# Moving the zero fill of two DRAM buffers from ScalarE's DMA queue, during step 1, to SyncE's, right after the expert weights are stored

### What is the reference?

```python
def _L0_xattn_ref(...):
    txt_proj = jnp.einsum('btd,de->bte', textual_features, Ws)
    feat_proj = jnp.einsum('bfd,de->bfe', features, W)
    h = jnp.tanh(txt_proj[:, None, :, :] + feat_proj[:, :, None, :] + b[None, None, :, :][..., 0, :])
    rho = jnp.einsum('bftd,d->bft', h, w[:, 0])
    ...
def _L1_ffn_ref(...):
    topk_idx, tw = _route(x, router_w, bias)
    ...
    y = jnp.einsum('etf,efd->etd', jax.nn.silu(h) * u, down_w)
    routed = jnp.einsum('etd,te->td', y, combine)
    sh = jax.nn.silu(x @ sh_gate_w) * (x @ sh_up_w) @ sh_down_w
    return (routed + sh).reshape(hidden_states.shape)

x = x + jnp.tanh(g_xattn[0]) * _L0_xattn_ref(_layernorm(x, axis=-1), ...)
x = x + jnp.tanh(g_ffn[0]) * _L0_ffn_ref(_layernorm(x, axis=-1), ...)
x = x + jnp.tanh(g_xattn[1]) * _L1_xattn_ref(_layernorm(x, axis=-1), ...)
x = x + jnp.tanh(g_ffn[1]) * _L1_ffn_ref(_layernorm(x, axis=-1), ...)
```

### Which lines change?

The two DMAs that fill `xs_rows` with zeros leave ScalarE's program, where they stood at slots 0 and 24 of step 1. SyncE now issues both, one after the other, after it has waited for all stores of the split `down` weights and before its first slot, and so ahead of the first reload of `w_scan`. Data, sizes and what waits for the fills are unchanged.

```diff
@@ -546,6 +546,12 @@
             for n in range(4):
                 sp.wait_ge(down_stored[n], 16 * len(range(n, EX, 4)))
+
+            sp.wait_ge(consts, 11)
+            zeros = peakT[2 * 32:P, :].unsqueeze(1)
+            for rows in xs_dram:
+                sp.dma_start(rows.rearrange("(n p) c -> p n c", p=P // 2),
+                             zeros.to_broadcast([P // 2, ROWS_G // (P // 2), 2 * D])).then_inc(zero_filled, 16)
 
             def load_w(dst, m, loaded):
 
@@ -1131,11 +1137,6 @@
 
             def slot(i, s, sc, st):
                 T = s * SLOTS + i
-                if s == 1 and i in (0, 24):
-                    act.wait_ge(consts, 11)
-                    zeros = peakT[2 * 32:P, :].unsqueeze(1)
-                    act.dma_start(xs_dram[i // 24].rearrange("(n p) c -> p n c", p=P // 2),
-                                  zeros.to_broadcast([P // 2, ROWS_G // (P // 2), 2 * D])).then_inc(zero_filled, 16)
                 if sc:
                     scan(i, sc)
```

### What did one profiled run look like?

One profiled execution on the slowest core, in us unless ns is written; L12 is line 12 of the kernel. 1 busy time (PEld: TensorE's weight loads), 2 busy tenths in 40 slices (PEclk: granted clock), 3 DMA queues, 4 the chain that ended last, 5 costly groups with the idle time before them and its releaser, 6 DMA issues.

```text
span 1610.2 us, 34527 instructions
## 1 busy us (share of the span) xinstructions
PE 1297.8 (81%) x11876; PEld 766.8 (48%) x11876; DVE 974.5 (61%) x2357; ACT 1061.5 (66%) x1739; POOL 592.6 (37%) x557
## 2 busy tenths in 40 slices
PE   4777776876589999987999799979997887688960
PEld 2212231333236654654565456555566576467750
DVE  7896556537853765388546775687448858123433
ACT  3999886975598799875987898777993241122110
POOL 2100121031544211426532445247335553735526
PEclk9877986988799999998999999989998899899995
DMA  6767600000132443354534654434337635459974
GB/s 177 234 197 196 155 10 26 27 27 27 46 105 73 119 120 85 94 133 104 151 87 106 155 150 118 132 109 148 86 111 183 169 102 152 160 139 242 253 206 119
DMA packets 227796, 202.55 MB, mean 126 GB/s; under 512 B 116747, under 2 KB 185523, under 8 KB 227635
## 3 DMA queue, kind: packets, MB, share of 16 engines
q1 hardware_dynamic: 203027, 154.19, 35.6%
q0 software_dynamic: 12288, 33.57, 6.7%
q10 hardware_dynamic: 12320, 12.58, 3.4%
HBM read 107.49 MB, written 67.63 MB: 109 GB/s over the span
## 4 chain that ended last, share of the span: by engine, by line
PE 40%; DVE 23%; ACT 20%; issue 8%; POOL 7%; DMA 2%; SPq 0%; POOLq 0%; ACTq 0%; DVEq 0%
ACT tanh_tiles L1129 16%; PE psF L901 7%; PE psE L752 5%; PE psE L754 4%; PE psE L753 4%; PE psY L752 2%; POOL xs_rows L711 2%; PE psF L758 2%; PE psY L753 2%; PE psY L754 2%; DVE xn L1322 2%; DVE stats L1296 2%; PE psF L752 2%; DVE xc L1465 2%; PE psF L754 2%
## 5 line engine op out<-in xcount | busy, mean ns | idle before, releaser
L1129 ACT ACTIVATE tanh_tiles<-feat,text_bias 128x512 f32<-128x512 f32 x1232 | 771.3, 714 | 68.5 <-DVE feat L1489 41.6
L901 PE MATMUL psF<-tanh_tiles,wslide 128*32 128x512 f32 x2464 | 375.4, 668 | 58.0 <-ACT tanh_tiles L1129 57.9
L690 POOL TENSOR_TENSOR hid<-tile,hid 128x512 f16<-128x512 f32 x128 | 149.5, 1168 | 454.4 <-ACT hid L1153 454.0
L1513 DVE TENSOR_TENSOR tile<-tile,psE 128x512 f32<-128x512 f32 x128 | 87.5, 683 | 224.2 <-ACT tile L1161 182.8
L738 POOL TENSOR_TENSOR work<-work 128x512 f16<-128x512 f32 (+1 forms) x80 | 95.1, 1194 | 199.1 <-DVE work L1647 199.1
L752 PE MATMUL psY<-down,hid 128*128 128x256 f16 x512 | 142.1, 278 | 31.7 <-POOL hid L690 20.7
L1153 ACT CAST hid<-tile 128x512 f16<-128x512 f32 x128 | 78.5, 613 | 129.3 <-DVE tile L1513 71.7
L711 POOL DMA_INDIRECT xs_rows<-xs,slot_i x128 | 126.2, 986 | 81.0 <-issue 72.7
L752 PE MATMUL psE<-xg,gate_hi 128*128 128x128 f16 x768 | 143.5, 222 | 13.8 <-DVE tile L1513 7.7
L752 PE MATMUL psE<-xg,up_hi 128*128 128x128 f16 x768 | 151.9, 226 | 2.0 <-ACT tile L1161 1.7
L753 PE MATMUL psE<-xg,up_hi 128*128 128x128 f16 x768 | 151.8, 226 | 0.0
(11 more groups left out here) (300 smaller groups left out, 2870.4 us busy)
## 6 DMA issues: line engine op xcount, KB each, us to landing
down<-down_split SPq DMA_DIRECT2D x208, 256.0 KB, 3.0
y_rows<-hid SPq DMA_DIRECT2D x96, 256.0 KB, 3.3
xs_rows<-peakT ACTq DMA_DIRECT2D x2, 6144.0 KB, 33.0
down_split<-hid SPq DMA_DIRECT2D x18, 256.0 KB, 3.3
xscan<-in_x SPq DMA_DIRECT2D x8, 512.0 KB, 5.0
x<-in_x SPq DMA_DIRECT2D x8, 512.0 KB, 4.6
w_lin<-w_split SPq DMA_DIRECT2D x15, 256.0 KB, 3.4
w_scan<-w_split SPq DMA_DIRECT2D x14, 256.0 KB, 3.0
```

The lines of the kernel that those rows point to most:

```text
L690: pool.tensor_tensor(hid_lo[:, n], tile[:, v.n % 2], hid_hi[:, n], ALU.subtract).then_inc(glo_done, 1)
L901: last = pe.matmul(psF[32 * j:32 * j + 32, RHO, :], wslide[:, c, 31 - g:63 - g], tanh_tiles[:, st.at(SETS, 2 * g + c) % HRING, j], start=g ...
L1129: act.activation(tanh_tiles[:, n % HRING, j], feat[:, c], ACT.Tanh, bias=text_bias[:, c, col:col + 1]).then_inc(h_ready, 1)
L1513: dve.tensor_tensor(tile[:, n], tile[:, n], psE[:, (2 * v.n + 1) % 3], ALU.mult).then_inc(g_done, 1)
```

### How fast was the old version?

| | |
|---|---|
| time, median of 3 runs | 1613.99 us (1611.95 to 1615.34) |
| the profiled execution | 1611.95 us, span 1610.2 us |
| TensorE busy | 1297.8 us (81%) |
| ScalarE busy | 1061.5 us (66%) |
| VectorE busy | 974.5 us (61%) |
| GpSimd busy | 592.6 us (37%) |
| DMA moved | 202.55 MB, mean 126 GB/s |
| of that on ScalarE's queue (q10), the two fills | 12.58 MB in 12320 packets |
| chain that ended last | PE 40%, DVE 23%, ACT 20%, issue 8% |

### What was expected?

It took TensorE's wait in step 1 for the w_scan reload, queued behind both fills on SyncE, as the bound: 1614 + 30 - 3, about 1641 us, range 1626 to 1652 us, chance of slower 0.89.

### What happened to the run time?

The edit cost 1.7% of the run time.

The changed kernel takes 1639.28 us (median; 1636.66 to 1642.3) against 1612.97 us for the kernel before in the same comparison (1609.02 to 1615.34). The ratio is 1.0167, with a 95% interval of 1.0136 to 1.0197: it is slower by 26.3 us. The forecast was 1641 us.

What follows compares the result with a forecast made beforehand.

Steps and rivals of the forecast that it cites:

- The fills can start at about 130 us.: SyncE, step 1: without a fill beside it, the last down_split store lands in 3.3 us, so fills issue at about 130 us.
- Two fills back to back take 62 to 66 us.: DMA engines, step 1: one fill takes 33.0 us, two keep them busy 62 to 66 us, until about 194 us.
- The reload stands behind them in an order-keeping queue.: SyncE's queue, step 1: served in order, so the w_scan reload, 3.0 us itself, lands behind the fills at about 197 us.
- the strongest way to the other side: DMA engines serve the small reload beside the fills, before 167 us; time stays near 1613 us; chance within 0.2%: 0.07.
- TensorE waits some 30 us longer, and ScalarE gives back 3 us.: Step 1: query projection, at 167.08 us before, waits some 30 us longer for w_scan; ScalarE's advance tanh returns perhaps 3 us.
- the lower clock: TensorE after the pause: a lower clock could add a few us, not counted in the 1641 us.
- What leaves ScalarE is almost nothing.: ScalarE, step 1: the two fill issues that leave its program cost it almost nothing.

### Why was the prediction right, and where its terms were off?

**The cause.** The two zero fills now stand ahead of the first reload of w_scan in SyncE's DMA queue, which is served in order. The reload landed at 193.2 us, 1.6 us after the second fill, and the query projection in step 1, which needs w_scan, waited 25.72 us for it and began at 193.33 instead of 167.08 us. With the fills issued right behind the reload, on the same queue, the kernel took 1612.43 us against 1612.3 us before (ratio 0.9999, 0.9981 to 1.0017). With the fills ahead but the reload on ScalarE's queue, issued in the middle of them, it took 1611.96 us (ratio 1.0003, 0.9983 to 1.0024). In either way the loss of 26.3 us is gone, to within 4 us. With four fills ahead instead of two it took 1702.47 us (a single execution), 63.2 us more than with two.

**"The fills can start at about 130 us."** They started at 128.30 us. The last store of the split down weights took 2.03 us in the chain of waits, not the 3.3 us that was assumed.

**"Two fills back to back take 62 to 66 us."** From 128.3 to 191.6 us, 63.3 us. The first landed 32.6 us after its issue and the second 30.7 us behind the first; with four fills ahead instead of two, each further one moved TensorE's first read of w_scan by 30.5 us. Taking the landing time of one fill (33 us) twice was nearly right; about 2 us of it are paid only once.

**"The reload stands behind them in an order-keeping queue."** Right, and the step on which all hung. The traces of before had shown only that a reload lands in 10.5 us in the middle of a fill on *another* queue. The Trainium skill, "DMA: Bandwidth & Descriptors", section "Queues, rings and completion order", says that each DMA engine takes the descriptors of one ring in ring order and goes round-robin between queue rows, packet by packet. The traces agree with both: 39.93 us behind two fills on the same queue, against 9.9 us beside them on another (10.5 us in the kernel before) and a median of 3.0 us over all reloads of that kernel. By that rule the strongest way to the other side, the small reload slipping past the fills and the time staying near 1613 us, was closed as long as the reload stayed on SyncE's queue.

**"TensorE waits some 30 us longer, and ScalarE gives back 3 us."** Here the sum was nearly right and its terms were not. The reload landed 4 us earlier than forecast (193.2, not 197 us), so TensorE began 26.25 us late, not 30. Of the 3 us to be given back by ScalarE's tanh done in advance, 0.8 us came. ScalarE did run ahead and then stood idle 27.21 us, but the chain of waits from 193.33 to 217.81 us runs through TensorE and VectorE, where those tanh are of no use; ScalarE's own first step behind the peaks, the negated peaks, began 28.0 us late (213.02 against 185.03 us). And the lower clock, named as a possible extra but left out of the sum, did come: after the idle stretch the projection ran at 0.50 instead of 1.00 of the full clock (1.2 instead of 2.4 GHz) and took 5.2 us instead of 3. So the peaks came 28.8 us late. A stretch of the cross attention behind them ran at a lower clock too (0.50, which is 1.2 GHz, in its first 2.2 us), as the windows view shows (before, then after; after the length come the busy times, and the last three numbers are granted clock, DMA share, GB/s):

```profile
214.80:219.60 4.80, 4.80 (x68) 4.34 (x68) 0.36 (x2) 4.80 (x9) 0.00 (x0) 0.84 0.00 0
```
```profile
242.80:248.80 6.00, 6.00 (x69) 5.51 (x68) 0.39 (x2) 5.36 (x9) 0.00 (x0) 0.66 0.01 1
```

The w_lin reload of the next step was issued 29.7 us late (316.59 against 286.92 us). The wait was forecast about 4 us too long; the give-back that mostly did not come and the clock that was left out make up some 6 us the other way. That these cancelled in part is luck: the mechanism was right, its sizes were not.

**What was given back came far later, and from TensorE's clock.** In the two profiled executions the shift is still 27.8 to 29.2 us from 740 to 1140 us, then 23.1 us at the negated peaks of the last tile (1290.33 against 1313.47 us) and 24.9 us at the end. Nearly all of that drop lies in one stretch ahead of those peaks. Here it is before, with two fills ahead of the reload, and with four:

```profile
1260.00:1290.30 30.30, 27.03 (x158) 15.50 (x159) 24.08 (x38) 6.97 (x12) 16.03 (x16) 0.83 0.58 152
```
```profile
1288.00:1313.50 25.50, 22.91 (x159) 13.99 (x160) 22.62 (x38) 6.78 (x13) 16.39 (x16) 1.00 0.76 194
```
```profile
1350.70:1381.00 30.30, 27.07 (x158) 15.46 (x159) 24.10 (x38) 6.97 (x13) 16.02 (x16) 0.83 0.60 153
```

The same matmuls took 4.8 us less at a granted clock of 1.00 than at 0.83. Before, the clock was 0.50 (1.2 GHz) from 1278 to 1284 us, behind 6 us in which TensorE was busy for 4.04; after, it held 1.00 (2.4 GHz) throughout. This is no answer to the stall: with four fills ahead the clock was 0.83 again and the shift against before stayed at 90.7 us from 490 us to these peaks, and with the reload issued on ScalarE's queue in the middle of the fills, where nothing stalled, the stretch took 27.95 us at 0.94. Why the clock differs there isn't known. The five executions of the changed kernel fall into two groups, 1636.66 to 1637.31 us and 1641.26 to 1642.3 us, as if some had this gain and some not; no trace of a slower one is there to show it. So the measured 26.3 us, nearer to the forecast of 27 us (1641 less 1614) than the 29 us by which the work behind step 1 was late, owes that to this stretch, as far as the traces go: luck again.

**"What leaves ScalarE is almost nothing."** Right: with both issues gone from ScalarE and the reload not held up, the kernel took 1612.43 us, as before. The old place, in two parts 47 us apart on ScalarE's queue, had cost nothing that shows beyond 3 us either way.

**How large the margin was.** With one fill ahead of the reload it landed at 162.3 us, 4 us before TensorE read it at 166.29 us, and the kernel took 1611.44 us (ratio 0.999, 0.9971 to 1.0008). From the issue of the fills at 128.3 us to the first read of w_scan there are 38 us; one fill and the reload fit in, two don't, and most of the second was paid for.

### What carries over to other kernels?

A bulk transfer that nobody needs soon goes behind the small loads that are needed soon, or on another queue: on one queue it delays them until it has drained, on another it stretched a 3 us load to 10 us. To price such a move, find the first load behind it in that queue's program order, add the lengths of what is ahead, and compare with the time of its first reader; only what exceeds that slack is paid, and then about one for one. If a stall is forecast, don't credit the work that another engine does in advance unless that engine ends the chain afterwards, and look whether TensorE comes back from the pause at half its clock.

### What did the runs show that was not expected?

The issue instruction itself can block for tens of microseconds. A fill's issue took 0.73 us with no fill ahead of it and 24.1 us behind another fill; with four fills, the third and fourth issue together 61 us. It depends on what is ahead and not on the transfer's own size: a reload of 256 KB behind one fill held SyncE for 24.02 us, behind two for 30.55 us, behind four for 30.54 us. In the timeline of the run with four fills:

```profile
128.18 24.85 SPq L554 DMA_DIRECT2D xs_rows<-peakT  x2
153.08 61.25 SPq L554 DMA_DIRECT2D spare_rows<-peakT  x2
214.44 30.54 SPq L559 DMA_DIRECT2D w_scan<-w_split  x1
```

The Trainium skill, "Perfetto Trace Analysis", section "DMA Instruction — HWDGE (DVE, Sync)", says that the recorded span of such an issue ends once its descriptors have been generated and the sequencer is free again, without the data movement, and that an engine may begin on them before they are all generated if they do not fit in the buffer. The rows of the changed kernel agree with the first: the second fill's issue ended at 153.2 us, 38.4 us before that fill landed. Whether the engines had begun on it by then no row shows. For SyncE this was free: with the urgent reload on ScalarE's queue, it sat 24.94 and 30.61 us in its issues and the kernel took 1611.96 us, as before. On an engine that computes, an issue of 24 us would hold up all that stands behind it; no run here put two fills back to back on ScalarE.
